# Self-attention with four of sixteen evacuations moved to ScalarE and scores on 32 rows

**Trace summary.** One profiled execution on the slowest core, in us unless ns is written; L12 is line 12 of the kernel. 1 busy time (PEld: TensorE's weight loads), 2 busy tenths in 40 slices (PEclk: granted clock), 3 DMA queues, 4 the chain that ended last, 5 costly groups with the idle time before them and its releaser, 6 DMA issues.

```text
span 1495.3 us, 28665 instructions
## 1 busy us (share of the span) xinstructions
PE 1238.7 (83%) x10071; PEld 828.5 (55%) x10071; DVE 1030.1 (69%) x1766; ACT 822.3 (55%) x1576; POOL 609.8 (41%) x772
## 2 busy tenths in 40 slices
PE   5999999999999998776767777777775676599998
PEld 3566676667766675444545545555453454446665
DVE  2465687777761225699999999999995999922211
ACT  2355566665652214687788887888882545421111
POOL 2122233333320000488888888888872333400000
PEclk7699999999999999899899999999995667779999
DMA  8200000110000001000000000000000000000000
GB/s 216 92 2 1 0 2 16 42 58 2 0 1 0 0 1 56 1 2 0 0 0 0 0 1 1 0 0 0 0 0 1 0 1 0 1 0 14 14 14 15
DMA packets 17940, 20.75 MB, mean 14 GB/s; under 512 B 2067, under 2 KB 16341, under 8 KB 17621
## 3 DMA queue, kind: packets, MB, share of 16 engines
q1 hardware_dynamic: 17877, 19.88, 4.4%
HBM read 15.68 MB, written 4.19 MB: 13 GB/s over the span
## 4 chain that ended last, share of the span: by engine, by line
PE 56%; DVE 18%; issue 13%; ACT 5%; POOL 3%; POOLq 3%; DVEq 1%; DMA 0%; ACTq 0%
PE SP L542 8%; DVE nmx L1389 8%; PE MP L656 8%; PE SP L807 8%; PE TP L561 7%; PE MP L572 4%; PE SP L677 4%; PE SP L726 4%; PE SP L525 4%; POOLq L409 2%; PE MP L587 2%; DVE ET L1401 2%; POOL E L410 2%; PE SP L705 2%; DVE mx L1143 1%
## 5 line engine op out<-in xcount | busy, mean ns | idle before, releaser
L1389 DVE TENSOR_REDUCE nmx<-SP 128x1 f32<-128x1024 f32 x256 | 311.5, 1217 | 15.1 <-PE SP L726 14.4
L1009 ACT ACTIVATE hT<-SP,nms,sim_scale 128x1024 f32<-128x1024 f32 x256 | 308.4, 1205 | 12.1
L410 POOL TENSOR_SCALAR E<-hT,rfac 128x1024 f16<-128x1024 f32 x256 | 287.3, 1122 | 43.5 <-issue 43.5
L726 PE MATMUL SP<-kq,ET 128*128 128x512 bf16 x512 | 168.1, 413 | 98.8 <-ACT hT L1009 94.8
L736 PEld LDWEIGHTS TP<-ident,E 128*128 128x128 f16 x2048 | 140.5, 104 | 97.7 <-POOL E L410 59.3
L736 PE MATMUL TP<-ident,E 128*128 128x128 f16 x2048 | 169.4, 230 | 16.1 <-POOL E L410 15.1
L1401 DVE TENSOR_SCALAR ET<-TP 128x1024 bf16<-128x1024 f16 x256 | 173.7, 679 | 2.0 <-PE TP L736 1.7
L955 ACT ACTIVATE ET<-TP 77x512 f32<-77x512 f32 x192 | 108.8, 591 | 115.3 <-PE TP L561 115.3
L369 POOL TENSOR_TENSOR E<-E,rec 128x1232 f32<-128x1232 f32 x32 | 72.0, 2252 | 189.6 <-DVE rec L1176 129.4
L369 POOL TENSOR_TENSOR hT<-hT,rec 128x1232 f32<-128x1232 f32 x32 | 72.3, 2259 | 175.9 <-DVE rec L1176 128.9
L542 PE MATMUL SP<-kq,QTr 128*128 128x308 f32 (+3 forms) x384 | 135.1, 462 | 3.3 <-DVE V L1086 2.5
(11 more groups left out here) (198 smaller groups left out, 2110.9 us busy)
## 6 DMA issues: line engine op xcount, KB each, us to landing
X<-in_x SPq DMA_DIRECT2D x4, 512.0 KB, 7.5
big<-in_L_xattn_W SPq DMA_DIRECT2D x2, 1024.0 KB, 11.8
scratch<-AT SPq DMA_DIRECT2D x4, 512.0 KB, 2.7
A<-scratch SPq DMA_DIRECT2D x2, 1024.0 KB, 5.3
big<-in_L_xattn_ff_w SPq DMA_DIRECT2D x1, 2048.0 KB, 7.4
out<-X SPq DMA_DIRECT2D x4, 512.0 KB, 2.9
w_L_xattn_ff_w<-in_L_xattn_ff_w SPq DMA_DIRECT2D x1, 1024.0 KB, 10.5
hT<-in_L_xattn_Wk SPq DMA_DIRECT2D x3, 256.0 KB, 6.9
```

Of the source, the lines that this page charges most:

```text
L410: g.tensor_scalar(RN[:, i, :], EX[:, i, :], rfac[:, i:i + 1], HROUND, ALU.mult, ALU.add).then_inc(signal("sa_rn"), 1)
L726: mm = pe.matmul(SP[:, 2 * (h % 2) + c, :], QM[:, h, :], KT1[:, h // HH, b * S + c * 512:b * S + (c + 1) * 512], start=True, stop=True)
L1009: s.activation(EX[:, h % SAB, :], SP[:, 2 * (h % 2):2 * (h % 2) + 2, :].rearrange("p a n -> p (a n)"), ACT.Exp, bias=nms[:, h % 2:h % 2 + ...
L1389: v.tensor_reduce(nmx[:, h % 2:h % 2 + 1], SP[:, 2 * (h % 2):2 * (h % 2) + 2, :].rearrange("p a n -> p (a n)"), AX, ALU.max, negate=True). ...
```

**Timings so far.**

| what | value |
|---|---|
| time, median of 3 runs | 1488.58 us (1485.81 to 1496.56) |
| profiled execution | span 1495.3 us; no other time is on record for it |
| TensorE matmul, busy | 1238.7 us (83%) |
| VectorE, busy | 1030.1 us (69%) |
| ScalarE, busy | 822.3 us (55%) |
| GpSimd, busy | 609.8 us (41%) |
| mean granted TensorE clock | 0.919 of full |
| stretch 900 to 1000 us (inside self-attention) | VectorE 96.44, ScalarE 81.61, GpSimd 82.50, TensorE 72.19 us busy of 100 |

**Task.**

```python
def _fq(x, delta, zp, n_bits):
    xi = round(x / delta) + zp
    return (clip(xi, 0.0, 2.0 ** n_bits - 1.0) - zp) * delta

def _attn(x, ctx, wq, wk, wv, wo, bo, dq, dk, dv, dw):   # called with x = ctx = h1
    q, k, v = ...                                        # (b, 16 heads, 1024, 16)
    sim = einsum('bhid,bhjd->bhij', _fq(q, dq, 128, 8), _fq(k, dk, 128, 8)) * SCALE
    attn = softmax(sim, axis=-1)
    out = einsum('bhij,bhjd->bhid', _fq(attn, dw, 0, 8), _fq(v, dv, 128, 8))
    return out.reshape(b, n, 256) @ wo + bo
h1 = _ln(x, ln1_g, ln1_b)
x = _attn(h1, h1, ...) + x
h2 = _ln(x, ln2_g, ln2_b)
```

**Modification.** The queries are masked twice a tile and half (even and odd heads of each 32-row group), and a head's scores use only its 32 rows. Heads with `h % 8` in (3, 7), that is 3, 7, 11 and 15 of each tile, are evacuated by ScalarE as relu(1279 - x), which is 255 less the limited value; a second matmul with a constant -255 in each of the eight blocks makes up for it, and the sign goes into `wo`. ScalarE's scale for the maximum and the exponential is read from a register. The layer-norm statistics of the previous tile, three steps with drains at turn 14, become one step each at turns 13, 14 and 15, with semaphores.

```diff
+EVA = (3, 7)
-        QM = et_all[:, 0:S].bitcast(BF16).rearrange("p (h q) -> p h q", h=H)
+        QM = et_all[:, 0:2 * P].bitcast(BF16).rearrange("p (f e q) -> p f e q", f=DC, e=2)
+        def evacuations(h):
+            on_act = h % HH in EVA
+            own = [u for u in range(H) if (u % HH in EVA) == on_act]
+            return "sa_pta" if on_act else "sa_pt", own.index(h), len(own)
...
@@ GpSimd
-            def sa_mask(t, pair):
-                h, half = 2 * pair, 2 * pair // HH
-                g.tensor_tensor(QM[:, h:h + 2, :], QT1[:, half, bass.ds(t * P, P)].unsqueeze(1).broadcast_to((P, 2, P)),
-                                head_of16[:, h % HH:h % HH + 2].unsqueeze(2).broadcast_to((P, 2, P)), ALU.mult).then_inc(signal("sa_qm"), 1)
+            def sa_mask(t, half):
+                q = QT1[:, half, t * P:(t + 1) * P] if isinstance(t, int) else QT1[:, half, bass.ds(t * P, P)]
+                g.tensor_tensor(QM[:, half], q.unsqueeze(1).broadcast_to((P, 2, P)),
+                                parity16[:].unsqueeze(2).broadcast_to((P, 2, P)), ALU.mult).then_inc(signal("sa_qm"), 1)
...
-                    if h % 2 and not last:
-                        sa_mask(t + 1, h // 2)
+                    if h == 1 and not first:
+                        sa_mask(t, 1)
+                    if h == HH + 1 and not last:
+                        sa_mask(t + 1, 0)
...
@@ TensorE
-                if h % 2 == 0:
-                    pe.wait_ge(signal("sa_qm"), H // 2 * t + h // 2 + 1)
+                if h % HH == 0:
+                    pe.wait_ge(signal("sa_qm"), DC * t + h // HH + 1)
+                half, i, e = h // HH, h % HH // 2, h % 2
                 for c in range(2):
-                    mm = pe.matmul(SP[:, 2 * (h % 2) + c, :], QM[:, h, :],
-                                   KT1[:, h // HH, b * S + c * 512:b * S + (c + 1) * 512], start=True, stop=True)
+                    mm = pe.matmul(SP[:, 2 * (h % 2) + c, :], QM[i * 32:(i + 1) * 32, half, e, :],
+                                   KT1[i * 32:(i + 1) * 32, half, b * S + c * 512:b * S + (c + 1) * 512], start=True, stop=True)
...
+            def sa_evacuated(t, h):
+                if h < 0:
+                    t, h = t - 1, h + H
+                if isinstance(t, int) and t < 0:
+                    return
+                name, before, of = evacuations(h)
+                pe.wait_ge(signal(name), t * of + before + 1)
...
             def sa_values(b, t, h):
-                pe.wait_ge(signal("sa_pt"), t * H + h + 1)
+                sa_evacuated(t, h)
...
+                on_act = h % HH in EVA
                 for c in range(TB):
-                    mm = pe.matmul(MP[:, 0, h * HD:(h + 1) * HD], PT[:, h % 2, c * P:(c + 1) * P],
-                                   V1[:, b * TB + c, h * HD:(h + 1) * HD], start=c == 0, stop=c == TB - 1)
+                    v = V1[:, b * TB + c, h * HD:(h + 1) * HD]
+                    mm = pe.matmul(MP[:, 0, h * HD:(h + 1) * HD], PT[:, h % 2, c * P:(c + 1) * P], v, start=c == 0,
+                                   stop=c == TB - 1 and not on_act)
+                    if on_act:
+                        mm = pe.matmul(MP[:, 0, h * HD:(h + 1) * HD], neg255[:], v, start=False, stop=c == TB - 1)
                 mm.then_inc(signal("sa_pv"), 1)
...
@@ ScalarE
+            sim_reg = act.alloc_register("sim_scale_bits")
+            act.reg_load(sim_reg, sim_scale[0:1, 0:1].bitcast(I32))
...
-                s.activation(nms[:, i:i + 1], nmx[:, i:i + 1], ACT.Copy, scale=sim_scale[:, 0:1]).then_inc(signal("sa_nms"), 1)
+                s.activation(nms[:, i:i + 1], nmx[:, i:i + 1], ACT.Copy, scale=sim_reg).then_inc(signal("sa_nms"), 1)
...
-                             bias=nms[:, h % 2:h % 2 + 1], scale=sim_scale[:, 0:1],
+                             bias=nms[:, i:i + 1], scale=sim_reg,
...
+            def sa_evacuate(t, h):
+                if h < 0:
+                    t, h = t - 1, h + H
+                if isinstance(t, int) and t < 0 or h % HH not in EVA:
+                    return
+                k = t * H + h
+                act.wait_ge(signal("sa_tp"), k + 1)
+                if not (isinstance(t, int) and k < 2):
+                    act.wait_ge(signal("sa_pv"), k - 1)
+                s.activation(PT[:, h % 2, :], TP16[h % 2], ACT.Relu, scale=-1.0, bias=cst1279[:]).then_inc(signal("sa_pta"), 1)
...
                     sa_exponentials(t, h)
+                    sa_evacuate(t, h - 3)
...
@@ VectorE
+            v.tensor_scalar(W["L3_xattn_a1_wo"][:], W["L3_xattn_a1_wo"][:], wo_sign[:], None, ALU.mult).then_inc(signal("wo_sign"), 1)
...
             def sa_evacuate(t, h):
                 k = t * H + h
+                if h % HH in EVA:
+                    return
...
-            def sa_statistics(t, i):
-                statistics(t, i, 1)
+            def sa_statistics(t, step):
+                if step == 0:
+                    v.bn_stats(bst[:, 0, :], row(X, t)).then_inc(signal("sa_bst"), 1)
+                elif step == 1:
+                    v.bn_aggr(mvt[:, 0, :], bst[:, 0, :]).then_inc(signal("sa_mvt"), 1)
+                else:
+                    v.tensor_copy(row(mv[1], t), mvt[:, 0, :]).then_inc(signal("mv1"), 1)
...
                 for h in range(H):
+                    if h > 12 and not first:
+                        dve.wait_ge(signal(("sa_x", "sa_bst", "sa_mvt")[h - 13]), t)
                     sa_max(t, h)
...
-                        if h == 14:
-                            sa_statistics(t - 1, 0)
+                        if h > 12:
+                            sa_statistics(t - 1, h - 13)
```

More of the change, by code:

```diff
@@ L110, in program @@
         head_of = sb("head_of", [P, HH])
-        head_of16 = sb("head_of16", [P, HH], BF16)
+        parity = sb("parity", [P, 2])
+        parity16 = sb("parity16", [P, 2], BF16)
+        wo_sign = sb("wo_sign", [P, 1])
+        neg255 = sb("neg255", [P, P], BF16)
+        cst1279 = sb("cst1279", [P, 1])
         cst = sb("cst", [P, T + 1])
@@ L348, in _ @@
             g.memset(VC16[:], 0.0).then_inc(signal("cst"), 1)
-            pool.wait_ge(signal("cst"), 5)
+            g.memset(neg255[:], -255.0).then_inc(signal("cst"), 1)
+            g.memset(cst1279[:], HROUND + 255.0).then_inc(signal("cst"), 1)
+            pool.wait_ge(signal("cst"), 7)
             pool.wait_ge(signal("css"), B)
@@ L410, in sa_round, with sa_tile @@
                 g.tensor_scalar(RN[:, i, :], EX[:, i, :], rfac[:, i:i + 1], HROUND, ALU.mult, ALU.add).then_inc(signal("sa_rn"), 1)
-            def sa_tile(t, last):
+            def sa_tile(t, first, last):
                 for h in range(H):
                     sa_round(t, h)
-                    if h % 2 and not last:
-                        sa_mask(t + 1, h // 2)
+                    if h == 1 and not first:
+                        sa_mask(t, 1)
+                    if h == HH + 1 and not last:
+                        sa_mask(t + 1, 0)
                     if h == 4:
@@ L421, in _ @@
             pool.wait_ge(signal("a_q"), 6 * NCH)
-            for pair in range(H // 2):
-                sa_mask(0, pair)
-            sa_tile(0, False)
+            for half in range(DC):
+                sa_mask(0, half)
+            sa_tile(0, True, False)
             with pool.Fori(1, T - 1) as t:
-                sa_tile(t, False)
-            sa_tile(T - 1, True)
+                sa_tile(t, False, False)
+            sa_tile(T - 1, False, True)
             powers(signal("mv1"), T, 3, mv[1][:, :, 1], 1.0, 1e-5)
@@ L717, in _ @@
             pe.wait_ge(signal("a_q"), 6 * NCH)
+            pe.wait_ge(signal("wo_sign"), 1)
             def sa_scores(b, t, h):
@@ L732, in sa_transposes @@
                 pe.wait_ge(signal("sa_rn"), k + 1)
-                if not (isinstance(t, int) and k < 2):
-                    pe.wait_ge(signal("sa_pt"), k - 1)
+                sa_evacuated(t, h - 2)
                 for c in range(TB):
@@ L833, in _ @@
                 s.activation(cnT[:, k, :], MP[:, 1, k * B * M:(k + 1) * B * M], ACT.Copy, scale=col("L0_xattn_g_c", k)).then_inc(signal("cT"), 1)
-            act.wait_ge(signal("cst"), 5)
+            act.wait_ge(signal("cst"), 7)
             def evacuate_keys(i):
@@ L1000, in _ @@
             act_chunks(qkv_chunk)
+            act.wait_ge(signal("keep_r"), 1)
+            sim_reg = act.alloc_register("sim_scale_bits")
+            act.reg_load(sim_reg, sim_scale[0:1, 0:1].bitcast(I32))
             def sa_exponentials(t, h):
@@ L1008, in sa_exponentials @@
                     act.wait_ge(signal("sa_rn"), k - SAB + 1)
-                s.activation(EX[:, h % SAB, :], SP[:, 2 * (h % 2):2 * (h % 2) + 2, :].rearrange("p a n -> p (a n)"), ACT.Exp,
-                             bias=nms[:, h % 2:h % 2 + 1], scale=sim_scale[:, 0:1],
+                s.activation(EX[:, h % SAB, :], SP[:, 2 * i:2 * i + 2, :].rearrange("p a n -> p (a n)"), ACT.Exp,
+                             bias=nms[:, i:i + 1], scale=sim_reg,
```

(23 more changed lines are left out.)

**Predicted.** VectorE and the two-buffer score loop were taken as near-equal limits in self-attention; evacuation and values would lengthen the loop to about 9.25 us per four heads against 7.9, +1.35 x 64 groups = +86 us: 1575 us, range 1510 to 1620.

**Outcome.** Slower: a run takes 9.7% more time than it did.

| what | before | after |
|---|---|---|
| time, median | 1492.57 us (1485.81 to 1497.08, 4 runs) | 1637.55 us (1636.37 to 1638.22, 4 runs) |
| ratio to before | 1 | 1.0966 (95% interval 1.0921 to 1.1011) |
| span of the profiled execution | 1495.3 us | 1635.9 us |
| mean granted TensorE clock | 0.919 | 0.744 |

What follows compares the result with a forecast made beforehand.

Steps and rivals of the forecast that it cites:

- the loop of the two score buffers: Self-attention: scores of head h+2 wait for head h's exponential; 1.94 us a head, near VectorE's 1.98, not shortened by relieving VectorE.
- The scores of head h+2 stand behind the values of head h-3: TensorE's ordered queue, even score buffer: ScalarE's evacuation and the values join the loop, about 9.25 us per four heads against 7.9.
- The evacuation was sized at 1.2 us: ScalarE's evacuation in the even buffer's loop: about as long as an exponential, estimated 1.2 us every four heads.
- the sixteen value matmuls at 0.7 us: TensorE, values of a ScalarE-evacuated head: eight matmuls of 0.36 us become sixteen, 0.7 us in the loop.
- The register may return 0.1 us a turn: ScalarE's scale read from a register: may take 0.1 us a turn off the score-buffer loop.
- 32-row scores pass the same columns: Self-attention score matmuls on TensorE: same columns, so off the score-buffer loop; no time was counted for them.
- The strongest other way, 1445 us: Self-attention: evacuation hides in ScalarE's slack, VectorE's relief counts in full, 43 us, giving 1445 us; faster had chance 0.15.

**Why the prediction was right in direction and wrong in size.**

The kernel became 145 us slower, where +86 us and a range up to 1620 us were forecast. The main cause is two costs of about the same size, each shown by a run of its own; the first of them was put at nothing in the forecast:

- **32-row scores, +85 us.** On the kernel before this alone gave 1578.68 us against 1493.96. It keeps TensorE's granted clock at 0.50 to 0.52 from 700 to 1200 us (0.93 to 0.95 before, in self-attention), with TensorE 97 to 98% busy in the records. This makes TensorE the limit, at 2.13 us a head plus 2.8 us a tile for the output projection.
- **ScalarE's evacuations behind the exponential, +90 us** with the scores on 128 rows (1566.55 against 1476.97 us with the evacuations on VectorE).
- **The register and the spread statistics, -17 us** (1476.97 against 1493.96 us).

The three sum to 157 us, and 145 were measured: the costs do not add in full, and why was not separated. With 128-row scores and the masks that these need, the rest of the change unaltered, the kernel was 71 us faster than with all of the change (1566.55 against 1637.55).

Point by point:

- *VectorE and the loop of the two score buffers are limits of about the same length, so that less work on VectorE brings little.* In the main right, though not shown by the 3.88 us for two heads that it was read from: that is the pace of the kernel, whichever limit sets it. An estimate from single durations of the loop, at the higher clock level, is some 3.7 us (0.6 from a score pair to its maximum, 1.21 the maximum, 0.29 the scale, 1.20 the exponential, 0.4 of gaps), 1.9 a head against VectorE's 1.98. And with the evacuations ahead of the exponential and 128-row scores VectorE was only 90% busy (97% with all evacuations its own), and the kernel was 13 us slower, not faster.
- *The scores of head h+2 stand behind the values of head h-3, and these behind an evacuation that starts only after the exponential of head h: about 9.25 us for four heads against 7.9, +86 us.* Right, and near in size: with all of the change but the 32-row scores, four heads took 9.1 us on average, and the kernel 1566.55 us, 73 us more than before (1493.96) and inside the forecast range. Moving the evacuations ahead of the exponential, with the same work, took 76 us away. The evacuation was sized at 1.2 us and took 1.1; the sixteen value matmuls at 0.7 us, and from their start to the next scores it was 0.45 us. With the terms as measured the sum gives 8.6 to 9.0 us (the register's 0.18 us counted in four or in two of the turns), so that 9.25 came so near is in part luck.
- *The register may return 0.1 us a turn.* Too little for ScalarE's work: 0.09 us on the scale and 0.09 on the exponential. In the kernel's time, with VectorE as the limit, the register and the spread statistics together gave 17 us, 0.07 us a turn.
- *32-row scores pass the same columns, so they lie off the loop.* **This is the step that failed.** The columns are the same, and a pair of score matmuls takes as long as on 128 rows at the same clock (1.03 against 1.01 us). But the clock of before was taken for granted, and with it every duration of TensorE: a score pair of 0.60 us at the higher level takes 1.03 at the lower, and transposes (mean 230 to 311 ns) and the f32 output projection (379 to 674 ns) slow down with it. With the 32-row scores alone the granted clock fell from 0.95 to 0.50 and the kernel lost 85 us. The forecast had no term for it and no rival with it, so the range ended at 1620 us.
- *The strongest other way, 1445 us, where the evacuation hides and VectorE's relief counts in full.* It did not come, and not even where the evacuation does hide: ahead of the exponential and with 128-row scores the kernel took 1490.30 us, which is 13 us more than with no evacuation moved.

That TensorE's stalls behind ScalarE's evacuations lowered the clock was the rival explanation. It falls as the main one, since the 32-row scores alone, with no evacuation on ScalarE, gave 0.50, and the evacuations with 128-row scores gave 0.80 to 0.83. The stalls do lower it somewhat: with the evacuations ahead of the exponential, the same work without the stalls, it was 0.93 to 0.95. Why 32-row scores hold the clock down is not shown: the runs show only that they do.

Not tried: scores on 64 rows, 32-row scores together with the better order of the evacuation, and the fewer masks on GpSimd without the 32-row scores that they serve.

**What to carry to other kernels.**

Before work moves to an engine that has time left, follow what its result releases: here 1.1 us of work, put behind an exponential, held up TensorE's ordered queue and with it the scores of the next head, and the same work one place earlier cost 76 us less. Here a matmul on 32 rows passed the same columns in the same time as one on 128, so nothing was gained on TensorE by the slice alone; what was lost is the clock, so look at the granted clock of the stage first when TensorE's work has changed shape. A part of a change that is worth keeping can hide in a loss: the register and the spread statistics alone were 17 us faster.

**What the runs showed of the hardware.**

- TensorE's granted clock was 0.50 to 0.52 (its lower level is 1.2 GHz) in every 100 us from 700 to 1200 us, with TensorE 97 to 98% busy in the records, when the scores used 32 of 128 rows; the same schedule with 128-row scores got 0.93 to 0.95 with 72 to 73% busy. Transposes and values used all 128 rows in both. A busy share in the records does not tell which level is granted: from 400 to 560 us of the kernel before, an earlier stage, 98% busy came with 1.00.
- ScalarE with a scale read from a register and not from a column of memory: 203 against 294 ns for one element a row, and 1113 against 1205 ns for 1024, about 90 ns in both. The Trainium skill, "ScalarE: Activation LUTs", section "What ACT_TABLE_LOAD costs", gives about 93 ns for each operand that is read through a per-row pointer; these rows agree.
- ScalarE read 128 x 1024 f16 from PSUM and wrote bf16 in 1106 ns, where VectorE took 674 to 679 ns for the same block.
